# ScalarE's order of piece cuts and V copies in the projection stage of an attention and mixture-of-experts kernel

### What is the reference?

```python
qkv = x @ W_qkv + b_qkv                       # q, k, v of 16 heads, 16 channels each
q, k, v = jnp.split(qkv.reshape(b, t, H, 3 * HS).transpose(0, 2, 1, 3), 3, axis=-1)
q, k = _apply_rope(q, cos, sin), _apply_rope(k, cos, sin)
att = jnp.einsum('bhqd,bhkd->bhqk', q, k) / jnp.sqrt(jnp.float32(HS))
att = jax.nn.softmax(jnp.where(causal, att, -1e9), axis=-1)
y = jnp.einsum('bhqk,bhkd->bhqd', att, v).transpose(0, 2, 1, 3).reshape(b, t, c)
x = _layernorm(x + y @ W_proj + b_proj)
x = _layernorm(x + expert_layer(x))           # gate, 8 experts, capacity 640
```

### What does the change do?

On ScalarE the copies of a chunk's second V half move behind `cut_hi` of groups 2 and 3 and `cut_mid` of groups 0 and 1 of that chunk. In chunk 0 the copies of both halves move there. VectorE's memset of ones covers all of v_s (128 x 8704 fp32) instead of the 512 columns of it that keep the ones.

```diff
--- before.py
+++ after.py
@@ -618,13 +618,13 @@
                 if n:
                     for g in (2, 3):
                         cut_mid(n - 1, g)
-                copy_v(n, 1 if n else 0)
                 for g in (2, 3):
                     cut_hi(n, g)
-                if n == 0:
-                    copy_v(n, 1)
                 for g in (0, 1):
                     cut_mid(n, g)
+                if n == 0:
+                    copy_v(n, 0)
+                copy_v(n, 1)
             for g in (2, 3):
                 cut_mid(CHUNKS - 1, g)
 
@@ -694,7 +694,7 @@
                                             ALU.subtract).then_inc(rest_ready, 1)
 
             nc.vector.memset(mean_s[:], 1.0 / C).then_inc(mean_set, 1)
-            nc.vector.memset(v_s[:, :, :, :, HS:VW].rearrange("p b t h w -> p (b t) (h w)"), 1.0).then_inc(v_ones_set, 1)
+            nc.vector.memset(v_s[:].rearrange("p b t h w -> p (b t h w)"), 1.0).then_inc(v_ones_set, 1)
             nc.vector.memset(row_max[0][:], 0.0).then_inc(folded[0], 1)
             dve.wait_ge(v_ones_set, 1)
             dve.wait_ge(wqk_loaded, 32)
```

### What does the profiler show before the change?

The page is one execution under the profiler, slowest core; times in us unless marked ns, Lnnn a source line. Parts: engine busy times, 40 slices in busy tenths (PEclk is TensorE's granted clock), DMA queues, the critical chain, the costliest instruction groups (busy, mean ns, idle before and its releaser), DMA issues. The chain is left out here.

```text
span 1315.9 us, 21809 instructions
## 1 busy us (share of the span) xinstructions
PE 1214.8 (92%) x7525; PEld 592.4 (45%) x7525; DVE 1112.1 (85%) x2620; ACT 769.8 (59%) x1096; POOL 256.2 (19%) x375
## 2 busy tenths in 40 slices
PE   7997899999999999999999999999966389999996
PEld 4552233333333333333333333332244279999996
DVE  4999898899899899899999998997079668888885
ACT  3562166766676677666666677677835445444452
POOL 2435002101201201201111111112214302111221
PEclk9996599999999999999999999999977789999999
DMA  5685252212112122122122121041158533333330
GB/s 178 184 210 133 41 57 54 62 36 54 52 47 54 42 56 54 33 65 54 33 66 54 33 66 30 9 116 32 35 146 231 200 115 100 113 106 112 104 110 18
DMA packets 99901, 108.64 MB, mean 83 GB/s; under 512 B 18636, under 2 KB 88655, under 8 KB 99792
## 3 DMA queue, kind: packets, MB, share of 16 engines
q1 hardware_dynamic: 96176, 98.79, 28.6%
q0 software_dynamic: 3616, 8.47, 1.8%
HBM read 72.92 MB, written 40.26 MB: 86 GB/s over the span
## 5 line engine op out<-in xcount | busy, mean ns | idle before, releaser
L638 ACT ACTIVATE probs<-scores 128x1024 f32<-128x1024 f32 (+3 forms) x640 | 539.2, 895 | 291.2 <-PE scores L475 290.8
L747 DVE TENSOR_REDUCE part_max<-ring 128x1 f32<-128x512 f32 x768 | 478.1, 683 | 24.3 <-PE ring L515 23.9
L515 PE MATMUL ring<-k_stack,q_stack 96*128 96x512 bf16 (+3 forms) x1280 | 400.9, 362 | 6.4 <-DVE scratch L729 0.9
L475 PE MATMUL scores<-q_stack,k_stack 99*128 99x512 bf16 (+3 forms) x1280 | 339.2, 349 | 8.4 <-DMA q_stack<-max_rows 5.9
L495 PE MATMUL out_p<-probs,v_s 128*17 128x512 f32 (+3 forms) x2560 | 295.7, 534 | 0.5 <-POOL probs L814 0.3
L515 PEld LDWEIGHTS ring<-k_stack,q_stack 96*128 96x128 bf16 x1280 | 114.1, 97 | 304.4 <-DVE part_max L747 146.3
L741 DVE CUSTOM_DVE_ANT_0 scratch<-ring,mask_s 128x384 f32<-128x384 f32 (+2 forms) x384 | 196.5, 554 | 32.2 <-PE ring L515 29.2
L475 PEld LDWEIGHTS scores<-q_stack,k_stack 99*128 99x128 bf16 x1280 | 112.8, 98 | 183.0 <-issue 57.4
L814 POOL TENSOR_SCALAR_AFFINE_SELECT probs<-probs 128x512 f32<-128x512 f32 x128 | 81.3, 635 | 396.5 <-ACT probs L638 380.5
L1424 PE MATMUL psY<-w_hi,h_hi 128*128 128x256 f32 x320 | 91.0, 284 | 0.0
L1458 ACT ACTIVATE h_whole<-psH,b_s 128x384 f32<-128x384 f32 (+1 forms) x128 | 66.9, 528 | 40.7 <-PE psH L1405 33.9
(11 more groups left out here) (136 smaller groups left out, 1285.3 us busy)
## 6 DMA issues: line engine op xcount, KB each, us to landing
w_whole<-w SPq DMA_DIRECT2D x16, 1024.0 KB, 7.5
q_stack<-pieces_d SPq DMA_DIRECT2D x192, 64.0 KB, 2.9
k_stack<-pieces_d SPq DMA_DIRECT2D x168, 64.0 KB, 3.1
o_d<-o_s SPq DMA_DIRECT2D x32, 256.0 KB, 2.3
slots_d<-no_row SPq DMA_DIRECT2D x8, 650.0 KB, 6.2
xe<-slots_d SPq DMA_DIRECT2D x8, 650.0 KB, 4.4
xin<-x SPq DMA_DIRECT2D x8, 512.0 KB, 4.6
pieces_d<-hi SPq DMA_DIRECT2D x32, 128.0 KB, 3.4
```

Source lines behind the costliest of these rows:

```text
L475: last = nc.tensor.matmul(scores[p][:, hh, off:CHUNK], k_stack[i][0:KROWS, kb // TPC, j, kb % TPC * P:(kb % TPC + 1) * P], q_stack[i][0:KR ...
L515: last = nc.tensor.matmul(slot[:, h * w:(h + 1) * w], q_stack[i][0:SROWS, qt // TPC, j + h, qt % TPC * P:(qt % TPC + 1) * P], k_stack[i][0 ...
L638: nc.scalar.activation(probs[n % NPROB][:, 2 * p:2 * p + 2, off:CHUNK], scores[p][:, :, off:CHUNK], ACT.Exp, scale=SCALE).then_inc(exp_don ...
L747: nc.vector.tensor_reduce(part_max[:, qt, j, t:t + 1], ring[m % 3][:, 0:w], axis=AX.X, op=ALU.max).then_inc(ring_read, 1)
```

### What were the times without the change?

| | |
|---|---|
| time, median of 3 runs | 1317.6 us (1316.53 to 1319.35) |
| the profiled execution, time and span | 1317.6 us, 1315.9 us |
| PE, DVE, ACT busy over the span | 1214.8, 1112.1, 769.8 us |
| stage of the 8 chunks | from the start to about 111 us of the span |
| DVE, PE, ACT, POOL busy from 60 to 80 us | 19.75, 19.11, 12.23, 6.83 us of 20 |
| granted TensorE clock, 0 to 100 us, by stretches of 20 us | 1.00 in each |

### Did it help?

Slower: a run takes 0.95% more time than it did.

The changed kernel takes 1331.61 us (median of 4 runs, 1329.55 to 1332.53) beside 1317.82 us before. The ratio is 1.0095, 95% interval 1.0074 to 1.0115: 12.5 us slower, between 9.8 and 15.2 us. The profiled executions took 1330.62 us after and 1317.6 us before; their spans differ by 13.0 us.

What follows compares the result with a forecast made beforehand. The prediction took VectorE to bound the stage of the eight chunks after chunk 2, at about 11.8 us a chunk. Its terms, 3.8 + 5.9 + 0.8 = 10.5 us slower, gave 1328.0 us, between 1324.0 and 1332.0 us.

Steps and rivals of the forecast that it cites:

- The large memset costs nothing: Before chunk 0: the memset takes 8.2 us from 1.5 us on, while VectorE is idle until 13.03 us anyway; cost 0.
- Chunk 0 delays V half 1 by 3.8 us: Chunk 0: cut of mid comes first, the copy of half 0 ends near 26.0 us; TensorE comes 3.8 us later.
- The step that failed: Behind chunk 0's wait: TensorE, and VectorE behind it, come 3.8 us later.
- The loop costs 5.9 us: After chunk 0: a chunk takes 12.8 to 13.0 us, 1.0 to 1.2 us more, six times, less x waits: 5.9 us.
- The deduction for the waits for x: Chunk loop: what TensorE waits for x already is taken off the six rounds' cost, leaving 5.9 us.
- The end costs 0.8 us: End of the chunk stage: the last copy of V stands before the clearing of out_p, 0.8 us.
- All later stages shift as a whole: After the eight chunks: only their stage changes, and what follows shifts as a whole.
- The strongest case against: Chunk stage: VectorE's backlog hides V half 0's late start, no loop closes, 1319 us; chances 0.04 same, 0.02 faster.

### Why was the prediction right in direction and size, and where its terms were off?

The forecast was 1328.0 us (1324 to 1332), 10.5 us slower, from four terms: the large memset 0, chunk 0 3.8, the loop over the other chunks 5.9, the end 0.8 us. Measured were 1331.6 us, near the upper end of the range, and by the ratio 12.5 us (9.8 to 15.2). In the profiled execution the stage ended 11.36 us later: 6.57 us in chunk 0, 4.18 us in the loop, 0.61 us at the end. That the sum comes within a microsecond of this is in part luck: chunk 0 was put 2.8 us too low and the loop 1.7 us too high.

**The main cause**, as the runs show it: the copies of V's second half out of psV (in chunk 0 of both halves) moved behind ScalarE's cuts, and TensorE takes its work in order, so its next V projection, which waits for psV, holds back the q and k projections that VectorE lives on. In chunk 0 this leaves TensorE idle for 4.38 us, and its clock falls behind the wait. In the other chunks it closes a loop: q and k projection of side 1, VectorE's multiply, rest and combine, ScalarE's cut_hi, cut_mid and copies, V projection, transposes, side 1 again. In the changed kernel the loop takes 12.6 us a chunk, TensorE waits 1.04 us for the copy in each, and VectorE, which before had set the pace with 11.8 us a chunk, waits 1.10 us. With the move in chunks 1 to 7 alone the kernel was 0.49% slower (6.5 us) and the stage ended 5.1 us later; with the move in chunk 0 alone it was 0.37% slower (4.9 us) and the stage ended 7.05 us later. The two add up to the whole to within 1.1 us (12.1 against 11.36 us in the trace).

**The large memset costs nothing: right.** Alone it gave a ratio of 1.0008 (0.9991 to 1.0024).

**Chunk 0 delays V half 1 by 3.8 us: right as far as it went.** The forecast had ScalarE's cut of mid come before the copy of V half 0, and V half 1 wait for both. V half 1 started at 26.45 us instead of 22.27 us, 4.2 us later, of which 0.47 us come from the first load of x, which varies from execution to execution.

**What that wait does to the clock: missed.** The step that failed is the one by which TensorE, and VectorE behind it, would come just the 3.8 us later: it shifted the work behind the wait as it stood, at the same durations. TensorE stood idle for 4.38 us, the granted clock fell from 1.00 to 0.56 between 26 and 32 us, and the work from V half 1 to side 1 of chunk 1 took 10.36 us instead of 7.97 us: 2.4 us more, for a total of 6.6 us. With five matmuls in the gap whose results nobody reads, the clock stayed at 1.00, the same work took 7.97 us, and the stage ended at 118.34 us instead of 121.68 us, 2.39 us of it by this and the rest by an earlier start. The Trainium skill, page "TensorE: Matmul & The Clock Gate", section "HAM oscillation — how this bites in real kernels", tells of a kernel in which waits for DMAs drop the clock again and again; the trace agrees that a wait does so, here once, at 4.38 us, and with a wait for ScalarE in the place of a DMA.

**The loop costs 5.9 us: right mechanism, too large.** The forecast walked once round the loop from side 1 to side 1 and found 12.8 to 13.0 us where a chunk took 11.8 us before, six times, less TensorE's waits for x. It cost 4.2 us. From VectorE's first multiply of side 1 in chunk 1 to that of chunk 7 the changed kernel takes 74.8 us (38.79 to 113.56 us), before it took 70.6 us (32.22 to 102.81 us). Two things were mis-sized. The walk used the durations of before, but the shift also parted two steps that had overlapped: the pair of rest subtractions of groups 0 and 1, 1.73 us before, took 1.37 us, with 0.2 us instead of 0.6 us of GpSimd's low step beside it. So the loop came out at 12.6 us. And the cost was counted six times, but it fell five times: the last round, from chunk 6 to chunk 7, took 11.73 us (101.83 to 113.56 us), no longer than before, as no further chunk has to be transposed between V half 0 and side 1. The deduction for the waits for x was not worked out either: six times 1.0 to 1.2 us is 6.0 to 7.2 us, and the walk had already left these waits out.

**The end costs 0.8 us: it cost 0.6 us.** The forecast put the last copy of V ahead of the clearing of out_p. VectorE did wait 0.99 us for the last logit copy before it cleared out_p; from its first multiply of side 1 in chunk 7 to the clearing it took 8.12 us instead of 7.51 us.

**All later stages shift as a whole: true up to the experts.** There another 1.2 us were lost in the profiled execution, because the granted clock came back later after a wait (0.74 instead of 1.00 in the same piece of the first expert). The program is the same there. Four kernels with ScalarE's order changed in part or the memset alone lost nothing there in their profiled executions, and one with ten extra matmuls 0.2 us, while the one with five extra matmuls lost the same 1.2 us; so it does not go with the first stage's order as such. What sets it off stays open, and it was not counted in the forecast.

**The strongest case against**, that VectorE's backlog hides the late V half (1319 us), fell: with the old order in chunk 0 and the new one in the others the stage would then have ended at about 111 us, and it ended at 115.4 us. A half step of the move shows how near it was. With the copies ahead of cut_mid in chunks 1 to 7, and chunk 0 as before, VectorE no longer waited for TensorE in the steady chunks and the ratio was 1.0015 (0.9996 to 1.0033). The stage still ended 2.7 us late in the trace, as VectorE's own work grew to 12.25 us a chunk: its rest subtractions took 2.60 us beside a GpSimd step that now ran later, 2.19 us before.

### What carries over to other kernels?

When a copy out of PSUM moves back in an engine's queue, ask which matmul waits for that buffer and what stands behind that matmul in TensorE's program order; then walk the loop once round and compare its length with the busy time a round of the engine that sets the pace. Where the loop is the shorter, the engine that sets the pace does not wait for it, though others may (TensorE 0.68 us a chunk with the half step); where it is the longer, each round pays the difference, here 12.6 against 11.8 us, and only the rounds that hold every step of the loop. Look at the granted clock behind any new wait of TensorE: here one of 4.38 us cost 2.39 us more, and those of 1.04 us left the clock at 1.00. Expect durations taken from overlapping engines to change when the steps move against each other.

### What did the runs show of the hardware?

- 4.38 us without work cost TensorE 2.39 us more behind it, at a granted clock of 0.56 in the stretch from 26 to 32 us. The waits of 1.04 us in each later chunk left the clock at 1.00 in each stretch of 14 us from 36 to 120 us.
- A pair of VectorE subtractions of 128x512 fp32 with both inputs in SBUF takes 1.28 us alone, 1.37 us where GpSimd's pair of the same size overlaps it by 0.2 us, 2.19 us where it overlaps by 1.0 us, and 2.60 us where it overlaps by 2.05 us; GpSimd's pair goes from 2.27 to 2.73 us in the last case. VectorE's multiplies, with one input in PSUM, take 0.73 to 0.75 us with or without GpSimd's pair beside them. The Trainium skill, page "SBUF — State Buffer", section "Who interferes with whom", says that such a VectorE instruction contends with a GpSimd instruction that reads SBUF; the traces agree.
- The memset of 128x8704 fp32 has a row of 7.31 us from 2.84 us, with 1.76 us of "issue" ahead of it, and the next row starts at 10.11 us. If all time from the end of the row before is the memset's, it takes 9.03 us, 1.04 ns an element, where the row alone gives 0.84 ns. The Trainium skill, page "VectorE: DVE Perf Modes", section "Zero memsets can be issued as uint32 (trn2)", says that a memset takes one cycle per element; an estimate with the 0.96 GHz of its section "Specifications" is 9.07 us for 8704 elements, which the first reading meets to 0.04 us. It is not exact for small ones: read in the same way, the memset of 128x512 in the kernel before takes 0.85 us (1.08 to 1.93 us), where its elements would be 0.53 us by the same estimate.
